# Normalisation on GpSimd, x + a x0 on ScalarE, sums in halves, and a new order of steps

**Profiler page.** The page is one execution under the profiler, slowest core; times in us unless marked ns, Lnnn a source line. Parts: engine busy times, 40 slices in busy tenths (PEclk is TensorE's granted clock), DMA queues, the critical chain, the costliest instruction groups (busy, mean ns, idle before and its releaser), DMA issues. The chain is left out here.

```text
span 924.4 us, 13709 instructions
## 1 busy us (share of the span) xinstructions
PE 824.0 (89%) x4368; PEld 652.9 (71%) x4368; DVE 716.7 (78%) x1567; ACT 464.4 (50%) x1020; POOL 364.5 (39%) x377
## 2 busy tenths in 40 slices
PE   4689999999999999999999699999999999999952
PEld 3568887888888888888888467666666666666731
DVE  5779897898989979989888446967696767776575
ACT  2346565556565565656555255544454444444421
POOL 4535643465345642564430023513342333333331
PEclk9789999999999999999999899977797778777865
DMA  6000011001110111001000520000000000000001
GB/s 186 1 1 24 24 46 46 29 19 47 46 46 6 42 46 47 28 19 47 1 1 2 188 85 1 24 23 24 24 23 23 23 23 23 23 24 23 18 29 45
DMA packets 34569, 32.42 MB, mean 35 GB/s; under 512 B 3524, under 2 KB 34244, under 8 KB 34500
## 3 DMA queue, kind: packets, MB, share of 16 engines
q1 hardware_dynamic: 34500, 31.56, 10.7%
HBM read 16.88 MB, written 14.68 MB: 34 GB/s over the span
## 5 line engine op out<-in xcount | busy, mean ns | idle before, releaser
L498 ACT ACTIVATE pT_hi<-bank 128x512 fp32r<-128x512 f32 x192 | 91.2, 492 | 100.7 <-PE bank L830 91.8
L545 ACT ACTIVATE x_all<-scores_ps,neg_max 128x384 f32<-128x384 f32 (+7 forms) x128 | 94.6, 739 | 37.2 <-DVE neg_max L675 36.8
L571 DVE TENSOR_TENSOR pT_lo<-bank,pT_hi 128x512 fp32r<-128x512 f32 x192 | 100.5, 547 | 14.9 <-ACT pT_hi L498 14.9
L675 DVE TENSOR_REDUCE neg_max<-scores_ps 128x1 f32<-128x384 f32 (+7 forms) x128 | 95.9, 751 | 20.0 <-PE scores_ps L803 19.3
L830 PE MATMUL bank<-ident,x_all 128*128 128x128 f32 x576 | 91.8, 277 | 16.5 <-DVE pT_lo L571 16.2
L376 POOL TENSOR_TENSOR rope_a<-x_all,cos_sb 128x384 f32<-128x384 f32 x60 | 61.5, 1025 | 106.6 <-ACT x_all L498 102.3
L1324 PE MATMUL cycle_ps<-h,w_sb 128*128 128x512 f32 x192 | 92.4, 617 | 12.0 <-ACT h L1090 12.0
L830 PEld LDWEIGHTS bank<-ident,x_all 128*128 128x128 f32 x576 | 66.0, 141 | 28.9 <-DVE pT_lo L571 21.7
L1039 POOL TENSOR_TENSOR h_w<-h,w_sb 128x256 f32<-128x256 f32 x48 | 36.4, 759 | 119.8 <-ACT h L1104 119.8
L722 PE MATMUL oT_ps<-pT_hi,v_hi 128*128 128x512 f32 x192 | 76.9, 400 | 1.6 <-issue 1.6
L1270 PE MATMUL made_ps<-x0T_hi,w_hi 128*128 128x512 f32 x128 | 71.0, 554 | 2.7 <-DVE x0T_lo L1136 2.7
(11 more groups left out here) (132 smaller groups left out, 2177.6 us busy)
## 6 DMA issues: line engine op xcount, KB each, us to landing
x_all<-x SPq DMA_DIRECT2D x16, 512.0 KB, 4.0
out<-x_all SPq DMA_DIRECT2D x16, 512.0 KB, 2.9
x<-x_all SPq DMA_DIRECT2D x12, 512.0 KB, 2.9
x_all<-x SPq DMA_DIRECT2D x6, 1024.0 KB, 6.3
x_all<-wqkv SPq DMA_DIRECT2D x1, 512.0 KB, 5.1
sin_sb<-sin_t SPq DMA_DIRECT2D x1, 512.0 KB, 6.9
cos_sb<-cos_t SPq DMA_DIRECT2D x1, 256.0 KB, 5.7
x_all<-wo SPq DMA_DIRECT2D x1, 256.0 KB, 5.4
```

The lines of the kernel that those rows point to most:

```text
L498: return nc.scalar.activation(out, in_, ACT.Copy)
L545: nc.scalar.activation(probs[u % 2][:, k, 0:keys], scores_ps[k % 2][:, 0:keys], ACT.Exp, bias=neg_max[:, u * G + k:u * G + k + 1], accum_o ...
L571: return dve.tensor_tensor(out, whole, hi.bitcast(F32), ALU.subtract)
L675: dve.tensor_reduce(neg_max[:, u * G + k:u * G + k + 1], scores_ps[k % 2][:, 0:keys], AX_X, ALU.max, negate=True).then_inc(max_ready, 1)
```

**Starting point.**

| | before |
| --- | --- |
| median of 3 runs | 920.91 us (916.87 to 923.62) |
| profiled execution, span | 924.4 us |
| PE busy | 824.0 us (89%) |
| DVE busy | 716.7 us (78%) |
| ACT busy | 464.4 us (50%) |
| POOL busy | 364.5 us (39%) |

**Computes.**

```python
x = x + attention(layernorm(x))            # first half, not touched
x = x + ffn(layernorm(x))                  # second half

def ffn(x):                                # x: (8, 1024, 256)
    gf = global_net(x.mean(axis=1))        # 256 -> 128 -> 64 -> 1, gelu, gelu, sigmoid
    out = x
    for _ in range(3):
        tf = coupling_net(out)             # 256 -> 256 -> 128 -> 64 -> 1, three gelus, sigmoid
        coupling = 0.1 + adaptive_range * (0.7 * gf + 0.3 * tf - 0.5) * 2.0
        out = out + coupling * twist(out)  # twist: [o_r, o_i, p_r, p_i] -> [p_r, -p_i, -o_r, o_i]
    return out
```

**Patch.** VectorE's `stats` also forms minus the mean. `ffn_scale` goes from VectorE to GpSimd, as x plus minus the mean, times rstd. The step `affine` on GpSimd forms two numbers per row, 1 + a rstd and minus the mean times a rstd, and ScalarE makes x + a x0 from them and x, in place of x; VectorE's `final` keeps the two updates with b. GpSimd adds its 128x1024 sums in two halves, with a signal for each, and ScalarE's `gelu1` and TensorE's `h2` wait for each half. The lists of all four engines have a new order.

```diff
@@ -192,6 +192,7 @@
         self.stats = sb("f_stats", [P, G, 6])
         self.moments = [sb(f"f_moments{n}", [P, G, 2]) for n in range(SLOTS)]
         self.var_eps = [sb(f"f_var_eps{n}", [P, G]) for n in range(SLOTS)]
+        self.minus_mean = [sb(f"f_minus_mean{n}", [P, G]) for n in range(SLOTS)]
         self.rstd = [sb(f"f_rstd{n}", [P, G]) for n in range(SLOTS)]
         self.first_x0 = sb("x0_0", [P, G, D])
         self.moments_ready = ctx.enter_context(nc.semaphore("f_moments_ready"))
@@ -212,21 +213,23 @@
     dve.wait_ge(f.moments_ready, m * G + G)
     dve.tensor_scalar(f.var_eps[slot][:], f.moments[slot][:, :, 1], EPS, None,
                       ALU.add).then_inc(f.var_ready, 1)
+    dve.tensor_scalar(f.minus_mean[slot][:], f.moments[slot][:, :, 0], -1.0, None,
+                      ALU.mult).then_inc(f.var_ready, 1)
 
 def ffn_rstd(pool, f, m, slot):
-    pool.wait_ge(f.var_ready, m + 1)
+    pool.wait_ge(f.var_ready, m * 2 + 2)
     pool.tensor_tensor(f.rstd[slot][:], f.var_eps[slot][:], f.minus_half[:].to_broadcast([P, G]),
                        ALU.pow).then_inc(f.rstd_ready, 1)
 
-def ffn_scale(dve, f, m, slot, x0, x_tiles):
-    dve.wait_ge(f.rstd_ready, m + 1)
+def ffn_scale(pool, f, m, slot, x0, x_tiles):
+    pool.wait_ge(f.rstd_ready, m + 1)
     for t in range(G):
-        dve.tensor_scalar(x0[:, t, :], x_tiles[t], f.moments[slot][:, t, 0:1],
-                          f.rstd[slot][:, t:t + 1], ALU.subtract, ALU.mult).then_inc(f.x0_ready, 1)
+        pool.tensor_scalar(x0[:, t, :], x_tiles[t], f.minus_mean[slot][:, t:t + 1],
+                           f.rstd[slot][:, t:t + 1], ALU.add, ALU.mult).then_inc(f.x0_ready, 1)
 
 def ffn_weight_loads(f, w):
@@ -491,6 +494,7 @@
             walk_batches(do)
             ffn_rstd(pool, f, 0, 0)
+            ffn_scale(pool, f, 0, 0, f.first_x0, [f.x_all[:, t, :] for t in range(G)])
         @block.scalar
         def _(act):
@@ -677,9 +681,6 @@
                                           negate=True).then_inc(max_ready, 1)
                     if kind == "turn_p":
                         u, j = rest
-                        if isinstance(b, int) and b == B and j == G:
-                            ffn_scale(dve, f, 0, 0, f.first_x0, first_tiles)
                         m = bb * BATCH_STEPS + FIRST_STEP[u] + j
                         skip = max(0, j - G * UNITS[u][0]) * P
                         r = (FIRST_STEP[u] + j) % PT_RING
@@ -860,27 +861,27 @@
 PERIODS = {
     "tensor": [
-        ("product", -1, 0), ("global", -1, 2), ("product", -1, 1), ("spread", -2, 1),
-        ("spread", -3, 2), ("product", -1, 2), ("h2", -1, 0), ("product", -1, 3), ("h3", -1, 0),
-        ("h2", -2, 1), ("h2", -3, 2), ("turn", 0, 0), ("turn", 0, 1), ("h3", -2, 1),
-        ("global", 0, 0), ("h3", -3, 2), ("global", 0, 1),
+        ("product", -1, 1), ("product", -1, 2), ("h2", -1, 0), ("product", -1, 3), ("h3", -1, 0),
+        ("h2", -2, 1), ("h2", -3, 2), ("h3", -2, 1), ("turn", 0, 0), ("turn", 0, 1), ("h3", -3, 2),
+        ("global", 0, 0), ("global", 0, 1), ("global", 0, 2), ("product", 0, 0), ("spread", -1, 1),
+        ("spread", -2, 2),
     ],
     "scalar": [
-        ("product", -1, 3), ("h3", -1, 0), ("h2", -2, 1), ("h2", -3, 2), ("turn", 0, 0),
-        ("turn", 0, 1), ("global", 0, 0), ("h3", -2, 1), ("h3", -3, 2), ("global", 0, 1),
-        ("squash", -2, 1), ("squash", -1, 0), ("global", 0, 2), ("squash", -3, 2),
-        ("product", 0, 0), ("product", 0, 1), ("gelu1", 0, 0), ("h2", 0, 0), ("gelu1", -1, 1),
-        ("product", 0, 2), ("gelu1", -2, 2),
+        ("gelu1", -3, 2), ("product", -1, 3), ("h3", -1, 0), ("h2", -2, 1), ("h2", -3, 2),
+        ("h3", -2, 1), ("turn", 0, 0), ("turn", 0, 1), ("h3", -3, 2), ("squash", -2, 1),
+        ("global", 0, 0), ("global", 0, 1), ("squash", -1, 0), ("global", 0, 2), ("squash", -3, 2),
+        ("final", -3, 0), ("product", 0, 0), ("product", 0, 1), ("gelu1", 0, 0), ("gelu1", -1, 1),
+        ("h2", 0, 0), ("product", 0, 2), ("final", -3, 1), ("final", -3, 2), ("final", -3, 3),
     ],
     "vector": [
-        ("scale", 0), ("stats", 1), ("turn", 0, 0), ("turn", 0, 1), ("dot", -2, 1), ("dot", -1, 0),
-        ("dot", -3, 2), ("squash", -2, 1), ("global", 0, 2), ("squash", -1, 0), ("squash", -3, 2),
-        ("mix", -1, 1), ("mix", -2, 2), ("final", -3, 0), ("final", -3, 1), ("final", -3, 2),
-        ("final", -3, 3),
+        ("squash", -3, 2), ("mix", -1, 1), ("mix", -2, 2), ("stats", 1), ("final", -3, 0),
+        ("final", -3, 1), ("final", -3, 2), ("final", -3, 3), ("turn", 1, 0), ("dot", -1, 1),
+        ("turn", 1, 1), ("dot", 0, 0), ("squash", -1, 1), ("dot", -2, 2), ("global", 1, 2),
+        ("squash", 0, 0),
     ],
     "gpsimd": [
-        ("dot", -1, 0), ("stats", 1), ("dot", -2, 1), ("dot", -3, 2), ("mix", -1, 1),
-        ("mix", -2, 2),
+        ("stats", 2), ("scale", 2), ("dot", 1, 0), ("dot", 0, 1), ("dot", -1, 2), ("affine", -1),
+        ("mix", 1, 1), ("mix", 0, 2),
     ],
 }
 AHEAD = max(step[1] for steps in PERIODS.values() for step in steps)
@@ -955,7 +956,9 @@
         gh2 = sb("gh2", [H3, 1])
         global_tanh = sb("global_tanh", [P, 1])
         base_coupling = [sb(f"base_coupling{n}", [P, 1]) for n in range(2)]
-        y_part = sb("y_part", [P, D])
+        a_rstd = sb("a_rstd", [P, G])
+        x_factor = sb("x_factor", [P, G])
+        x_offset = sb("x_offset", [P, G])
         made_ps = [psum(f"made_ps{n}", [P, G * P]) for n in range(3)]
         cycle_ps = [psum(f"cycle_ps{c}", [P, G * P]) for c in range(FFN_CYCLES)]
@@ -986,11 +989,16 @@
         scaled_ready = cycle_sems("scaled_ready")
         state_ready = cycle_sems("state_ready")
         minus_b_ready = sem("minus_b_ready")
+        a_rstd_ready = sem("a_rstd_ready")
+        affine_ready = sem("affine_ready")
         y_part_ready = sem("y_part_ready")
         y_ready = sem("y_ready")
         y_stored = sem("y_stored")
         block = ctx.enter_context(nc.Block())
+        def x_tile(m, t):
+            return x_all[:, m * G + t, :]
         @block.sync
         def _(sp):
@@ -1022,15 +1030,33 @@
                     m, slot = n + ahead, (r + ahead) % SLOTS
                     if kind == "stats":
                         ffn_rstd(pool, f, m, slot)
+                    if kind == "scale":
+                        at_least(pool, x0_turned, (m - SLOTS + 1) * DC)
+                        at_least(pool, y_ready, (m - SLOTS + 1) * (2 * G))
+                        ffn_scale(pool, f, m, slot, x0[slot], [x_tile(m, t) for t in range(G)])
                     if kind == "mix":
                         c, = rest
 
                         pool.wait_ge(parts_ready[c], (m + 1) * c)
                         at_least(pool, h1_ready[c], m * DC)
-                        other = made[slot][:, 0:DC, :] if c == 1 else part_a[:]
-                        pool.tensor_tensor(mixed_sb[c][:], part_b[c][:], other,
-                                           ALU.add).then_inc(mix_ready[c], 1)
+                        for k in range(DC):
+                            other = made[slot][:, k, :] if c == 1 else part_a[:, k, :]
+                            pool.tensor_tensor(mixed_sb[c][:, k, :], part_b[c][:, k, :], other,
+                                               ALU.add).then_inc(mix_ready[c], 1)
+                    if kind == "affine":
+                        a_b = state[FFN_CYCLES - 1][slot % 2]
+                        pool.wait_ge(state_ready[FFN_CYCLES - 1], m * 2 + 2)
+                        at_least(pool, y_part_ready, m * G)
+                        pool.tensor_tensor(a_rstd[:], a_b[:, 0, :], f.rstd[slot][:],
+                                           ALU.mult).then_inc(a_rstd_ready, 1)
+                        pool.wait_ge(a_rstd_ready, m + 1)
+                        pool.tensor_tensor(x_offset[:], a_rstd[:], f.minus_mean[slot][:],
+                                           ALU.mult).then_inc(affine_ready, 1)
+                        pool.tensor_scalar(x_factor[:], a_rstd[:], 1.0, None,
+                                           ALU.add).then_inc(affine_ready, 1)
                     if kind == "dot":
                         c, = rest
                         pool.wait_ge(h3_ready[c], m + 1)
@@ -1059,7 +1085,7 @@
                         e, = rest
                         act.wait_ge(made_done, m * (2 * DC) + e + 1)
-                        at_least(act, mix_ready[FFN_CYCLES - 1], m - SLOTS + 1)
+                        at_least(act, mix_ready[FFN_CYCLES - 1], (m - SLOTS + 1) * DC)
                         nc.scalar.activation(made[slot][:, e, :], made_ps[(DC + e) % 3][:],
                                              ACT.Copy).then_inc(made_ready, 1)
                     if kind == "global":
@@ -1081,11 +1107,11 @@
                         c, = rest
                         if c == 0:
                             act.wait_ge(made_ready, m * (2 * DC) + DC)
-                        else:
```

(33 more changed lines are left out.)

**Estimate beforehand.** TensorE was taken as the bound, busy 91.66 of 100 us at a granted clock of 0.80. Of 7 us a group (2 idle, 5 clock), 3.2 us times 11 groups gave some 35 us, hence 886 us, range 852 to 926.

**Outcome.** Faster: a run takes 5.8% less time than it did.

The kernel after takes 868.24 us (867.54 to 869.52, 4 runs) and the kernel before, run beside it, 922.26 us. The ratio is 0.9423, with a 95% interval of 0.9379 to 0.9467. The profiled execution of the kernel after has a span of 868.0 us, that of the kernel before 924.4 us.

A forecast was written before the change was run, and what follows sets the result against it.

The forecast's parts named there:

- this idle, its length and the lower clock that goes with it: TensorE idles 1.97 us before the transposes of x0, waiting for VectorE's normalisation; granted clock 0.80, about 5 us a group.
- the order: In TensorE's list, the transposes stand behind more other matmuls, so that their input should be there; called what counts.
- 4 x 408 ns: VectorE's normalisation, taken from it by the change; part of the 3.6 us per group.
- the relief of VectorE: Work taken from VectorE: normalisation, 4 x 408 ns, and x + a x0, 4 x 502 ns, together 3.6 us per group.
- 3.2 us a group: Gain expected per group of 512 rows in the second half, times 11 groups, some 35 us.
- a possible 7: Per group, about 2 us of TensorE idle and about 5 us of clock that could be had; not all expected.
- the dependent global matmuls: On TensorE, three of them now stand side by side; a reason not to expect all 7 us.
- the tight chain: Finals, GpSimd's normalisation and the transposes follow closely on each other; a reason not to expect all 7 us.
- The allowance: For the dependent global matmuls and the tight chain, only 3.2 of the possible 7 us a group was taken.
- The way to the other side: GpSimd's 3 us replace VectorE's 1.6; idle grows 1.5 us a group, about 937 us; slower by over 1%: chance 0.17.
- the 854 ns of VectorE's 128x128 update of x: VectorE's remaining update: part of its average is waiting, some of which goes when GpSimd's long sums are cut and moved.

**Why the prediction was right in its mechanism, and where it was off.**

**The main cause.** Before, TensorE idled for 1.94 us ahead of the transposes of every group, waiting for VectorE, and its granted clock was 0.81 over the eleven groups. In the kernel after, that idle is gone and the clock is 0.98; a group takes 19.42 us instead of 24.05. That this is the cause is shown by putting an idle back: with TensorE's two transposes moved two steps earlier and all else as in the kernel after, TensorE idled for 2.61 us a group, about half of it ahead of the transposes, the clock was 0.89, and the kernel took 917.6 us instead of 868.2. The prediction named this idle, its length and the lower clock that goes with it, and that was right. How much clock is lost does not follow from the length of the idle, though: with 1.94 us a group it was 0.81, with 2.35 us (the normalisation on GpSimd alone) 0.85 and with 2.61 us 0.89, each in one profiled execution.

**Which part removes it.** The prediction laid the weight on the order: the transposes stand behind more other matmuls. That step was incomplete. The new order alone, with all arithmetic on its old engines, took 887.9 us; the moved work alone, in the old order, took 862.5 us; and x + a x0 on ScalarE alone took 859.0 us. Either cure removes the same wait, so the two do not add up. With the work moved, the new order brings nothing more: 868.2 us against 862.5. Within the new order the place of the transposes does decide, as their move by two steps showed; but the order is not the only way to remove the idle. In the old order one part carries the gain: four VectorE operations of 502 ns ahead of the normalisation, together about as long as the idle of 1.94 us.

**The normalisation on GpSimd.** The prediction counted its 4 x 408 ns among the relief of VectorE. In the old order that term is worth nothing: with the normalisation on GpSimd alone the kernel took 924.6 us, a ratio of 1.0007 to the kernel before. The transposes wait for the normalisation wherever it is made, and GpSimd needs 2.17 us for four tiles, VectorE 1.38. In the new order this part was not tried by itself.

**The size.** The prediction took 3.2 us a group out of a possible 7 (2 of idle, 5 of clock), because of the dependent global matmuls and the tight chain, and came to 35 us. Measured were 4.63 us a group, 1.1 of them idle time and 3.5 clock. The allowance was too large: the three global matmuls side by side cost TensorE 2.5 and 2.4 us of waiting over 260 us, and with x + a x0 on ScalarE alone 5.5 us a group were had (18.53 us instead of 24.05). The drain behind the last transposes was not in the sum at all, and became 12.1 us shorter; the filling of the pipeline was not either, and became 6.6 us longer. So 868.2 us came out, not 886, inside the range of 852 to 926; that range reached up to no change at all, so the number by itself says little for the mechanism.

**The way to the other side.** The prediction held that GpSimd's slower normalisation might lengthen the idle by 1.5 us a group, to 937 us. Its four operations took 2.17 us, not 3, and in the kernel after they were done 1.7 us before TensorE needed them. In the old order, where it was needed at once, the idle grew by 0.4 us only, to 2.35 us, and the time did not change.

**The waits within VectorE's update.** The prediction read part of the 854 ns of VectorE's 128x128 update of x as waiting, some of which would go with GpSimd's long sums cut and moved. That was right: it takes 351 ns in the kernel after. But with x + a x0 on ScalarE alone, VectorE still stood still for 2.48 us beside GpSimd's whole sum, and the kernel was the fastest of all. So this waiting was not what the gain hung on.

The Trainium skill, in TensorE: Matmul & The Clock Gate, section A second HAM failure mode: psum-queue depth-cycling, reports another kernel in which short, frequent idles between groups of matmuls, there from cycling through PSUM banks, made the clock swing between its two levels and cost throughput by that. The traces here agree, with another reason for the idle: idles of 1.94 us, once in 24 us, go with a clock of 0.81, and without them it is 0.96 (x + a x0 on ScalarE alone) or 0.98 (the whole change).

What stays open is which step of the new order costs what the whole change loses against x + a x0 on ScalarE alone (868.2 and 859.0 us). The traces show where it lies: TensorE idles for 0.83 us a group in the one and not at all in the other, and the fifth group's transposes come at 594.3 and at 586.4 us. The longer filling goes with the new order: in the three kernels that have it these transposes come at 591.7 to 594.3 us, in the four with the old order at 586.4 to 587.7. Busy time times clock over the eleven groups, an estimate of TensorE's work at full clock, goes with it too: about 200 to 202 us in the new order, 196 to 197 in the old. Also open is what the halves of GpSimd's sums are worth, as no run has them alone.

**What to carry to other kernels.**

Where TensorE waits once per period, price the wait by more than its length: add the time that the same matmuls lose at the lower clock behind it, which here was larger than the wait (3.5 us a group against 1.1 us of idle). Take that price from a trace, as a longer idle did not always go with a lower clock. Then look for a short piece of work ahead of that wait that another engine can take; 2 us of VectorE work a group sent to a half idle ScalarE did more by itself than the whole change (859.0 and 868.2 us). Work that merely changed its engine on the same chain (the normalisation) gave nothing, and the two cures of one wait did not add up.

**What the runs showed of the hardware that was not expected.**

The clock also falls with hardly any idle time. With the moved work alone TensorE was busy for 209.33 of 210.53 us, and the clock was still 0.94. One fall in its timeline of TensorE:

```profile
685.06 1.10 PE L1358 MATMUL cycle_ps<-w_sb,h 128*128 128x64 f32 x8
686.10 0.28 PE L1311 MATMUL global_ps<-gh,gw_sb 128*64 128x1 f32 x2
686.30 0.79 PE L1292 MATMUL made_ps<-x0T_hi,w_hi 128*128 128x512 f32 x1
686.89 0.63 PE L1293 MATMUL made_ps<-x0T_lo,w_hi 128*128 128x512 f32 x1
```

Ahead of it lie small matmuls, of 64 columns and of one; then matmuls of 512 columns take 0.63 us instead of 0.40. All five falls in the eleven groups came 1.5 to 3.1 us after the start of the eight one-column matmuls of the global net, which come once in two groups; whether these cause the falls was not tried. Being busy by the profile and keeping the clock are not the same.

VectorE's update with two inputs in SBUF stood still beside GpSimd's sum (2.48 us against 0.34, with x + a x0 on ScalarE alone), while its statistics of 128x256 did not: in the kernel after, four of them took 1.40 us right beside the sum, and 1.39 us with GpSimd idle with x + a x0 on ScalarE alone. The small operation behind them (line 214, 128x4) stood still beside the sum, with 0.94 us, where it took 0.17 us with GpSimd idle.

```profile
701.12 1.40 DVE L208 BATCH_NORM_STATS2 f_stats<-x_all 128x6 f32<-128x256 f32 x4
701.21 0.40 PE L1293 MATMUL made_ps<-x0T_hi,w_lo 128*128 128x512 f32 x1
701.41 2.50 POOL L1046 TENSOR_TENSOR mixed<-part_b,part_a 128x512 f32<-128x512 f32 x2
...
703.00 0.94 DVE L214 TENSOR_SCALAR f_var_eps<-f_moments 128x4 f32<-128x4 f32 x1
```

The same two operations with x + a x0 on ScalarE alone, GpSimd idle:

```profile
698.08 1.39 DVE L208 BATCH_NORM_STATS2 f_stats<-x_all 128x6 f32<-128x256 f32 x4
...
699.96 0.17 DVE L214 TENSOR_SCALAR f_var_eps<-f_moments 128x4 f32<-128x4 f32 x1
```

The Trainium skill, in SBUF — State Buffer, section Who interferes with whom, says that a VectorE instruction with two SBUF inputs contends with a GpSimd instruction that reads SBUF, and one with a single SBUF input outside the two-port modes does not. The times of the update and of the statistics agree with it; in which mode line 214 ran, no row shows.
